# An attention loop with another written order of the work on each engine for even and odd steps

### What is the reference?

```python
q = x @ wq_lat @ wq_heads; k = x @ wk_lat @ wk_heads; v = x @ wv_lat @ wv_heads
q, k, v = (t.reshape(Bx, Tx, 16, 8).transpose(0, 2, 1, 3) for t in (q, k, v))
att = jnp.einsum('bhqd,bhkd->bhqk', q, k) * SCALE
att = jnp.where(causal[None, None], att, -jnp.inf)
att = jax.nn.softmax(att, axis=-1)
y = jnp.einsum('bhqk,bhkd->bhqd', att, v)
```

### Which lines change?

The single list of items, which strictly alternated "max" and "exp" in the order 0 to 4, becomes two lists, one for even and one for odd steps. The even step has one projection as its third item; both projections of a sequence are thus made in steps 0 and 2 of four instead of at the ends of steps 0 and 1. The four products of a quad are all made in the step after it, in an order that depends on the parity; one of them was made two steps later before. The turn of the maxima moves behind the fourth item in the even step and behind the sixth in the odd one; the turn back of the output is last in the odd step. The orders on VectorE, ScalarE and GpSimd follow, and on VectorE the reciprocal of the denominators stands ahead of the joining of the maxima, the normalisation behind it. SyncE's stores of the projected rows follow the new places. No instruction of the arithmetic is added or taken away, and the ring stays at three pairs.

```diff
@@ -79,13 +79,16 @@
 FIRST, LAST = -2, QUADS + 1
 UNITS = 5
 RING = 3
-ITEMS = tuple((kind, n) for n in range(UNITS) for kind in ("max", "exp"))
+EVEN_ITEMS = (("exp", 1), ("max", 3), ("project", None), ("max", 4), ("exp", 4), ("max", 0), ("exp", 2), ("exp", 0), ("max", 1), ("exp", 3), ("max", 2))
+ODD_ITEMS = (("exp", 1), ("max", 2), ("exp", 2), ("max", 4), ("exp", 4), ("max", 0), ("exp", 3), ("max", 3), ("max", 1), ("exp", 0))
+MAX_ORDER = ((3, 4, 0, 1, 2), (2, 4, 0, 3, 1))
+EXP_ORDER = ((1, 4, 2, 0, 3), (1, 2, 4, 3, 0))
+MASK_ORDER = ((4, 2, 1, 0, 3), (2, 1, 4, 0, 3))
+PRODUCT_ORDER = ((0, 1, 3, 2), (2, 1, 3, 0))
 AHEAD = {"max": 2, "exp": 0, "max_rows": 1, "turn_back": -2}
-EXTRA_ITEMS = {0: (("project", 0),), 1: (("project", 1),)}
 DIAGONALS = (0, 2, 1, 3)
 PV_BANKS = (6, 7)
-PRODUCTS = {("exp", 0): (2, 3), ("exp", 2): (1, 0), ("exp", 3): (1, 1), ("exp", 4): (1, 2)}
-LAST_READ = (0, 3, 0, 3, 2)
+READERS = ((0,), (1, 3), (0,), (1, 3), (2,))
 QUAD_AT = (0, 16)
 EARLY = 2
 LATE = 8
...
+    return EVEN_ITEMS if gs % 2 == 0 else ODD_ITEMS
+
+
+def nth(order, gs, n):
+
+    return order[gs % 2].index(n)
+
+
+def last_read(gs, n):
+
+    return max(PRODUCT_ORDER[gs % 2].index(kb) for kb in READERS[n])
 
 
 def projects(gs):
 
-    return 0 <= gs and gs // 4 + EARLY < B
+    return 0 <= gs and gs // 4 + EARLY < B and gs % 2 == 0
 
 
 def present(kind, gs):
...
@@ -539,19 +552,18 @@
                         sp.dma_start(qk[ROWS * rg + M_ROWS.start:ROWS * rg + M_ROWS.stop, slot, 0].rearrange("p r (q t) -> p (r q) t", t=P),
                                      mT_sb[24 * rg:24 * rg + 24, (gs + 1) % 2, :]).then_inc(s_m[slot], 16)
                 q = gs % 4
-                if q and projects(gs):
+                if q and projects(gs - gs % 2):
                     heads_at = 4 * (g - q) + EARLY * HEADS
                     if q == 1:
                         wait_apart(sp, s_p1, g - q + 2, s_passed)
                         store_late(heads_at, 0, 0)
                     elif q == 2:
-                        wait_apart(sp, s_split, 3 * (g - q) + 4, s_passed)
+                        wait_apart(sp, s_split, 3 * (g - q) + 6, s_passed)
                         store_late(heads_at, 0, 1)
+                        store_late(heads_at, 0, 2)
+                    else:
                         wait_apart(sp, s_p1, g - q + 4, s_passed)
                         store_late(heads_at, 1, 0)
-                    else:
-                        wait_apart(sp, s_split, 3 * (g - q) + 6, s_passed)
-                        store_late(heads_at, 0, 2)
                 elif q == 0 and projects(gs - 4):
                     wait_apart(sp, s_split, 3 * g, s_passed)
...
+            def step(gs, g):
+                if 0 <= gs - BLANK_FROM < BLANKS // BLANK_ROWS:
+                    blank_rows(gs - BLANK_FROM)
+                if gs % 2 == 0:
+                    mask_unit(gs, g, 4)
+                    next_v(gs, g)
+                    mask_unit(gs, g, 2)
+                    mask_unit(gs, g, 1)
+                    mask_unit(gs, g, 0)
+                    mask_unit(gs, g, 3)
+                    split_maxima(gs, g)
+                else:
+                    next_v(gs, g)
+                    mask_unit(gs, g, 2)
+                    mask_unit(gs, g, 1)
+                    split_rows(gs, g, 0)
+                    mask_unit(gs, g, 4)
+                    split_rows(gs, g, 1)
+                    mask_unit(gs, g, 0)
+                    split_maxima(gs, g)
+                    mask_unit(gs, g, 3)
+                    split_rows(gs, g, 2)
 
...
+            def probabilities(gs, g, n):
+
+                at = nth(EXP_ORDER, gs, n)
+                if 0 <= gs < QUADS:
+                    act.wait_ge(s_st, UNITS * g + at + 1)
+                    if gs == 0 and at == 0:
+                        act.wait_ge(s_bew, 32)
+                    if gs >= 2:
+                        act.wait_ge(s_pv, NT * (g - 2) + last_read(gs, n) + 1)
+                    bank = pair_at(gs, "exp", n)
+                    act.activation(pT[:, gs % 2, n, :], ps[:, bank:bank + 2, :].rearrange("p a b -> p (a b)"),
+                                   ACT.Exp).then_inc(s_exp, 1)
+                if at == 2 and TAIL <= gs < QUADS:
+                    copy_yT(gs - TAIL, gs - TAIL)
+
+            def copy_pair(gs, g):
+
+                if present("turn_back", gs):
+                    pair = (gs - 3) // 2 % 2
+                    act.wait_ge(s_pv, NT * (g - 1))
+                    ge(act, s_tb, g - 5)
+                    act.activation(outT[:, pair, :], ps[:, PV_BANKS[pair], :], ACT.Copy).then_inc(s_outT, 2)
+
+            def copy_max_rows(gs, g):
+
+                if present("max_rows", gs):
+                    act.wait_ge(s_tm, g + 2)
+                    if gs - 1 >= 0:
+                        slot = (gs - 1) % 4
+                        act.wait_ge(s_m[slot], 8 * (g - 1 - slot) + 32)
+                    act.activation(mT_sb[:, (gs + 1) % 2, :], ps[0:48, rows_bank(gs), 0:64].bitcast(BF16),
+                                   ACT.Copy).then_inc(s_mT, 1)
+
+            def late_rows(gs, g):
+
                 for n in range(UNITS):
                     b = late_batch(gs, n)
                     if b is not None:
@@ -906,33 +974,28 @@
                         keep_v(b - 1)
                     if gs == -1 and n == UNITS - 1:
                         keep_v(B - 1)
-                    if 0 <= gs < QUADS:
-                        act.wait_ge(s_st, UNITS * g + n + 1)
-                        if gs == 0 and n == 0:
-                            act.wait_ge(s_bew, 32)
-                        if gs >= 2:
-                            act.wait_ge(s_pv, NT * (g - 2) + LAST_READ[n] + 1)
-                        bank = pair_at(gs, "exp", n)
-                        act.activation(pT[:, gs % 2, n, :], ps[:, bank:bank + 2, :].rearrange("p a b -> p (a b)"),
-                                       ACT.Exp).then_inc(s_exp, 1)
-                    if n == 0 and present("turn_back", gs):
-
-                        pair = (gs - 3) // 2 % 2
-                        act.wait_ge(s_pv, NT * (g - 1))
-                        ge(act, s_tb, g - 5)
-                        act.activation(outT[:, pair, :], ps[:, PV_BANKS[pair], :], ACT.Copy).then_inc(s_outT, 2)
-                    if n == 2 and TAIL <= gs < QUADS:
-                        copy_yT(gs - TAIL, gs - TAIL)
-                    if n == 1 and present("max_rows", gs):
-
-                        act.wait_ge(s_tm, g + 2)
-                        if gs - 1 >= 0:
-                            slot = (gs - 1) % 4
-                            act.wait_ge(s_m[slot], 8 * (g - 1 - slot) + 32)
-                        act.activation(mT_sb[:, (gs + 1) % 2, :], ps[0:48, rows_bank(gs), 0:64].bitcast(BF16),
-                                       ACT.Copy).then_inc(s_mT, 1)
-                if gs % 4 < 2 and projects(gs):
-                    copy_rows(gs, g, gs % 4)
+                    if n == 1:
+                        copy_max_rows(gs, g)
+
+            def step(gs, g):
+                if gs < 0:
+                    late_rows(gs, g)
+                elif gs % 2 == 0:
+                    probabilities(gs, g, 1)
+                    copy_rows(gs, g)
+                    copy_max_rows(gs, g)
+                    probabilities(gs, g, 4)
+                    probabilities(gs, g, 2)
+                    probabilities(gs, g, 0)
+                    probabilities(gs, g, 3)
+                else:
+                    probabilities(gs, g, 1)
+                    copy_pair(gs, g)
+                    probabilities(gs, g, 2)
+                    probabilities(gs, g, 4)
+                    copy_max_rows(gs, g)
+                    probabilities(gs, g, 3)
+                    probabilities(gs, g, 0)
 
...
                 if gs >= TAIL:
-                    k = UNITS * (gs - TAIL) + items(gs)[at][1]
+                    k = UNITS * (gs - TAIL) + nth(EXP_ORDER, gs, items(gs)[at][1])
                     if k >= 2:
                         pe.wait_ge(s_exp, UNITS * TAIL + k - 1)
...
@@ -1221,58 +1289,113 @@
 
             def products(gs, g, kb):
 
+                if not 0 <= gs < QUADS:
+                    return
                 buf, slot = gs % 2, gs % 4
                 bank = PV_BANKS[gs // 2 % 2]
-                if kb == 0:
+                order = PRODUCT_ORDER[gs % 2]
+                if kb == order[0]:
                     pe.wait_ge(s_vcur, g + 1)
                     if gs % 2 == 0:
                         ge(pe, s_yq, g - 2)
                         pe.wait_ge(s_mT, g + 2)
-                if kb < 3:
-                    pe.wait_ge(s_masked, UNITS * g + 3 + kb)
+                pe.wait_ge(s_masked, UNITS * g + max(nth(MASK_ORDER, gs, n) for n in range(UNITS) if kb in READERS[n]) + 1)
                 for i in range(4):
                     rg, head = divmod(i, 2)
```

(229 more changed lines are left out.)

3 lines of the change are left out of this document (removed).

### What does the profiler show before the change?

The page is one execution under the profiler, slowest core; times in us unless marked ns, Lnnn a source line. Parts: engine busy times, 40 slices in busy tenths (PEclk is TensorE's granted clock), DMA queues, the critical chain, the costliest instruction groups (busy, mean ns, idle before and its releaser), DMA issues. The chain is left out here.

```text
span 1180.7 us, 31510 instructions
## 1 busy us (share of the span) xinstructions
PE 1019.0 (86%) x8446; PEld 608.8 (52%) x8446; DVE 830.3 (70%) x2411; ACT 742.6 (63%) x1311; POOL 632.6 (54%) x1195
## 2 busy tenths in 40 slices
PE   4488888988888898987788998866999999999875
PEld 3453333333333333333345665535888888888732
DVE  5677887778777877777779998433666666666637
ACT  4577777777777767775655666414666666666616
POOL 4236666666666666664423777771444444444344
PEclk9899999999999999998996999878999999999988
DMA  8313333333332333333243111112222222221166
GB/s 217 94 47 93 99 96 103 95 100 87 97 108 86 99 95 99 100 99 111 71 150 115 54 54 57 54 60 68 61 64 64 64 58 63 62 65 54 43 224 210
DMA packets 135606, 107.47 MB, mean 91 GB/s; under 512 B 32203, under 2 KB 127874, under 8 KB 135538
## 3 DMA queue, kind: packets, MB, share of 16 engines
q1 hardware_dynamic: 124722, 87.45, 26.3%
q0 software_dynamic: 8544, 17.78, 4.2%
q10 hardware_dynamic: 2272, 1.45, 0.4%
HBM read 55.96 MB, written 50.69 MB: 90 GB/s over the span
## 5 line engine op out<-in xcount | busy, mean ns | idle before, releaser
L1542 DVE TENSOR_REDUCE maxima<-ps 128x8 f32<-128x1024 f32 x320 | 381.2, 1220 | 119.4 <-PE ps L1164 107.3
L916 ACT ACTIVATE pT_area<-ps 128x1024 f32<-128x1024 f32 x320 | 327.1, 1024 | 138.0 <-PE ps L1196 136.8
L704 POOL TENSOR_SCALAR_AFFINE_SELECT pT_area<-pT_area 128x256 f32<-128x256 f32 (+1 forms) x448 | 190.3, 439 | 103.7 <-ACT pT_area L916 103.2
L806 POOL DMA_INDIRECT ys_dram<-quad_area,place_cur x139 | 133.0, 957 | 192.6 <-issue 135.7
L1237 PE MATMUL ps<-pT_area,quad_area 128*32 128x512 f32 (+3 forms) x2048 | 190.7, 446 | 0.0
L796 POOL DMA_INDIRECT xs_dram<-quad_area,idx_cur x128 | 123.1, 962 | 74.9 <-issue 73.6
L1196 PE MATMUL ps<-quad_area 64*128 64x512 bf16 (+3 forms) x1024 | 125.5, 302 | 39.4 <-DVE maxima L1542 37.9
L1404 PE MATMUL ps<-quad_area 128*128 128x256 f32 (+1 forms) x456 | 130.0, 367 | 6.3 <-issue 4.5
L1405 PE MATMUL ps<-quad_area 128*128 128x256 f32 (+1 forms) x456 | 128.5, 364 | 0.0
L1164 PE MATMUL ps<-quad_area 61*128 61x128 bf16 (+2 forms) x1792 | 126.2, 242 | 0.0
L1024 ACT ACTIVATE xnT<-ps,be_cur 128x256 f32<-128x256 f32 (+1 forms) x228 | 94.4, 447 | 47.6 <-PE ps L1405 47.3
(11 more groups left out here) (237 smaller groups left out, 1523.1 us busy)
## 6 DMA issues: line engine op xcount, KB each, us to landing
qk_dram<-split_area SPq DMA_DIRECT2D x192, 128.0 KB, 2.3
quad_area<-qk_dram SPq DMA_DIRECT2D x256, 96.0 KB, 2.3
row_area<-xs_dram SPq DMA_DIRECT2D x63, 132.0 KB
pT_area<-ys_dram SPq DMA_DIRECT2D x16, 512.0 KB, 5.0
pT_area<-in_L_ffn_We SPq DMA_DIRECT2D x12, 384.0 KB, 7.0
out_dram<-pT_area SPq DMA_DIRECT2D x7, 512.0 KB, 2.9
xs_dram<-row_area SPq DMA_DIRECT2D x5, 528.0 KB, 4.2
split_area<-in_L_ffn_We SPq DMA_DIRECT2D x12, 192.0 KB, 3.6
```

Of the source, the lines that this page charges most:

```text
L704: return pool.affine_select(out=blocks, in_=blocks, compare_op=ALU.is_ge, fill=0.0, base=0, pattern=[[0, count], [1, P]], channel_multipli ...
L806: pool.indirect_dma_start(ys_dram, at, ys[:, ns % 2, h, :], None).then_inc(s_yst[ns % 2], 16)
L916: act.activation(pT[:, gs % 2, n, :], ps[:, bank:bank + 2, :].rearrange("p a b -> p (a b)"), ACT.Exp).then_inc(s_exp, 1)
L1542: dve.tensor_reduce(to, ps[:, bank:bank + 2, :].rearrange("p a (j k) -> p a j k", k=P), AX, ALU.max).then_inc(s_mxf, 1)
```

### What were the times without the change?

| | before |
|---|---|
| median time of 3 runs | 1185.63 us (1181.59 to 1186.27) |
| profiled execution | 1182.42 us, span 1180.7 us |
| TensorE matmul busy | 1019.0 us, 86% |
| VectorE busy | 830.3 us, 70% |
| ScalarE busy | 742.6 us, 63% |
| GpSimd busy | 632.6 us, 54% |
| VectorE reduction of a bank pair to maxima (L1542) | 320 times, 1220 ns each |
| ScalarE exponential of a bank pair (L916) | 320 times, 1024 ns each |

### Did it help?

The edit saved 3.2% of the run time.

The changed kernel took 1147.65 us (median of 4 runs, 1146.06 to 1149.2) against 1185.66 us before: a ratio of 0.9682 (95% interval 0.9666 to 0.9698), 38.0 us faster. Its profiled execution has a span of 1144.3 us.

The account below looks back on a forecast made before the run. The prediction took TensorE to bound the attention loop, with about 0.89 us idle a step, mostly from the ring. Winning 0.35 us a step, 22 us in all, from 1185.66 us gave 1163 us, between 1138 and 1187.

Parts of the forecast that it names:

- idle time from the ring: Attention loop: most of TensorE's idle time, about 0.89 us a step, is waiting in the ring, released by VectorE's reduction.
- 0.35 us won a step: Attention loop: estimated net gain of the new orders per step after allowing for unseen new waits, 22 us in all.
- the range: Whole kernel: the predicted time lies between 1138 and 1187 us, around 1163 us.
- the some 0.45 us that had been counted: Attention loop: the new orders leave about 0.9 of 1.8 us idle per two steps, before allowing for new waits.
- an allowance for new waits: Attention loop: reserve for waits the prediction couldn't see, bringing the count to 0.35 us won a step.
- the most that an order alone can win: TensorE in the attention loop: its idle time, about 0.89 us a step, 57 us over 64 steps, as no work is removed.
- VectorE's backlog around the odd step's end: New order, odd step's end and next even step's start: backlog crosses the ring, some 0.4 us per two steps.
- the turn of the maxima waiting for GpSimd's split: New order, even step: the turn waits for denominators, joining and GpSimd's split, similar in size to 0.4 us per two steps.
- The strongest way that was seen to a slower kernel: Late odd-step turn delays even-step scores by key, 1 us per step pair; about 1200 us; chance of slower 0.15.
- VectorE's 31.7 us before its reductions: Old attention loop, 160 us: VectorE's idle time read wholly as waiting for TensorE.
- TensorE's 8.1 us before the scores by key: Old attention loop, 160 us: TensorE's idle time there read wholly as released by VectorE's reduction.

### Why was the prediction right, and which of its terms was mis-sized?

The main cause of the measured 38.0 us: in the old order TensorE waited again and again in its ring of three bank pairs for a reduction of 1.22 us on VectorE (27.0 us in 40 steps), and in the new order not once in 40 steps, because products and projection stand between the items at a pace that VectorE keeps. Shown by shortening the reductions to 0.69 us, with half of the scores left out of them: the old order fell by 48 us, the new one by 1.8 us, which is within the noise. And shown by placement: with the new order's products moved together its cycle of four steps went from 30.36 us to 33.17 us (in a cycle at the full clock), about the old order's 33.10 us.

- That the loop was bound by TensorE with idle time from the ring, and that spreading its long work would take it away: right, by the runs above.
- The term that was mis-sized is "0.35 us won a step": it measured 0.69 us (33.10 less 30.36 us, by four). That the time still fell into the range is in part luck, as three errors stand in that sum. The ring gave back more than the some 0.45 us that had been counted before an allowance for new waits: 0.68 us a step (27.0 us in 40). Other waits took back more than the allowance of 0.1 us: some 0.4 us a step (24.3 us where 7.7 us had been). So idle time fell by 0.31 us a step, near the 0.35 us, but by other parts. The rest, 0.38 us, had been put at nothing, as 0.89 us of idle time a step was held to be "the most that an order alone can win".
- The 0.69 us stay below that figure, but its reason, that only idle time can be won, doesn't hold: of the 2.74 us a cycle 1.51 came out of rows that count as busy (294.97 to 279.86 us in ten cycles). Of these 0.42 us a cycle are the products themselves, 119.37 to 115.17 us, where two are now issued together. For the rest, the other groups taken singly kept their busy times, so their rows must lie over each other more. In the old order the scores of an item with masks began at 369.24 us and those of the next item, which waited, at 370.01 us, 0.77 us later, with 0.38 us shown as idle; without a wait such a pair is 0.23 us apart (376.35 and 376.58 us). That wait cost 0.54 us, and 0.16 us of it stood under "busy". The profile models the ends of matmuls, so this split into idle and busy is the profile's; the 0.54 us come from the starts alone.

```profile
369.24 0.39 PE L1164 MATMUL ps<-quad_area 61*128 61x128 bf16 x8
370.01 0.34 PE L1196 MATMUL ps<-quad_area 64*128 64x384 bf16 x2 [0.38 <-DVE maxima L1542]
```

```profile
376.35 0.39 PE L1164 MATMUL ps<-quad_area 61*128 61x128 bf16 x8
376.58 0.38 PE L1196 MATMUL ps<-quad_area 64*128 64x512 bf16 x2
```

The Trainium skill has a mechanism that fits, in "TensorE: Matmul & The Clock Gate", section "Step-by-step: what each phase is for": one matmul's drain lies over the next one's fill, and only a matmul that stands alone shows its drain. The trace agrees: 0.23 us between the starts of two groups of matmuls whose rows are 0.39 and 0.38 us long.

- Two stalls were forecast for the new order, VectorE's backlog around the odd step's end (0.4 us per two steps) and, of similar size, the turn of the maxima waiting for GpSimd's split. Neither is there: TensorE waits 0 us for VectorE and for GpSimd in ten cycles. The reasoning had found the tight place, though. With the projection moved from there to the end of the even step both appeared (1.19 and 0.94 us a cycle) and the time was 1173.94 us.
- The strongest way that was seen to a slower kernel was the late turn and transfer of the maxima in the odd step, for which the scores by key of the even step could wait. That wait came, with 1.40 us a cycle (0.70 us for each pair of steps, 1 us had been priced), and did not turn the sign, since the ring gave more. A wait of the same size was not foreseen: 1.03 us a cycle for ScalarE's copy of the early projection, itself held by the store out of the same tile.
- Two readings of the rows gave a whole idle time to one releaser: of VectorE's 31.7 us before its reductions 29.1 us are waits for TensorE, and of TensorE's 8.1 us before the scores by key 7.6 us are waits for VectorE. Nothing in the sum hangs on it.
- What stays open: the place of the turn back was not tried by itself, and neither was an order without the two new waits. They are 24.3 us idle in 40 steps; what would be left of that as a gain isn't known.

### What carries over to other kernels?

Where two engines share a short ring, count for each reader the time between two of its items on the writer's queue, with everything that is issued between them, and compare it with the reader's time for one: alternating kinds of items is not enough when products of 0.4 to 1.1 us stand on one side. To learn what a reader's length costs before rewriting an order, shorten its work and time that: here one such run of the old order showed 48 us, and one of the new order that nothing of it was left. And the idle rows of a pipelined writer don't hold all that an order can win, as a wait can also break an overlap: one shown as 0.38 us idle cost 0.54 us here.

### What did the runs show of the hardware?

- A reduction out of PSUM took 1220 ns for 1024 elements in each partition and 690 ns for 512, so 1.04 ns for each element more and some 160 ns besides. The Trainium skill's "VectorE: DVE Perf Modes", section "The TRN2 errata — SBUF-src ops pay a fixed extra latency per instruction", gives 120 cycles plus one per element for work from PSUM to SBUF, at 0.96 GHz: an estimate of 1.19 and 0.66 us, 0.03 us under the traces. Rows of neighbours overlap: in the kernel after, five full reductions in a row took 5.77 us together, so they started some 1.14 us apart.

```profile
369.46 5.77 DVE L1668 TENSOR_REDUCE maxima<-ps 128x8 f32<-128x1024 f32 x5
```

- The granted clock fell for a short time in most cycles of the kernel with its products together (mean 0.95 over a cycle, so mostly 2.4 GHz and in part 1.2 GHz). In this stretch of it the matmuls take longer after two waits:

```profile
236.52 0.39 PE L1260 MATMUL ps<-quad_area 64*128 64x512 bf16 x2 [0.79 <-DVE maxima L1668]
...
237.95 0.56 PE L1260 MATMUL ps<-quad_area 64*128 64x256 bf16 x4 [0.82 <-DVE maxima L1668]
238.44 1.94 PE L1307 MATMUL ps<-pT_area,quad_area 128*32 128x512 f32 x8
```

The product of 1.07 us took 1.94 us here, and the granted clock from 238.40 to 241.50 us was 0.51, the lower of the two levels. In the next step but one the same two waits stood before it (at 254.84 and 256.27 us), it took 1.07 us, and the clock from 256.50 to 259.50 us was 1.00. What decides between the two wasn't found.
